# A two-layer graph network: zero writes moved ahead of the table rows, sums cleared by GpSimd, whole-row sort steps, second normalization in three parts

### Which function is being tuned?

```python
# gnn: Wh = x @ W.T (8 heads x 32), e = leaky_relu(e_left[src] + e_right[dst])
alpha = softmax of e over the edges (and the self loop) of each dst
out = segment_sum(Wh[src] * alpha, dst)
# ffn: the same with h = x @ W_gat (4 heads x 4), then
scores = layernorm(agg).mean over heads; top 2 of 4; w = softmax(top scores)
out = sum over e of g[e] * (gelu(x @ W1[e] + b1[e]) @ W2[e] + b2[e])
# both
x = x + gnn(layernorm(x)); x = x + ffn(layernorm(x))
```

### Which lines change?

SyncE writes the zeros before the table rows, each write of a tile group split into rows 0 to 111 and 112 to 124. GpSimd clears most of the sums early (`BODY` from column 3360 of 13600). Row sort steps inside a partition act on whole rows of 1024 keys where they acted on halves. The second normalization is computed in parts of 20, 20 and 10 tiles as chunks of the combination end; ScalarE takes VectorE's two copies of each tile, and the two buffers that the combination loads into move, as the projection is now written beside it.

```diff
+LN_PARTS = [0, 20, 40, 50]
...
-        WS = [part[0][:, k * XL * D:(k + 1) * XL * D].rearrange("p (t d) -> p t d", t=XL) for k in range(2)]
-        CTB = [part[0][:, (2 + k) * XL * D:(3 + k) * XL * D].rearrange("p (t d) -> p t d", t=XL) for k in range(2)]
+        WS, CTB = ([LOOP[:, FO[3] + k * XL * D:FO[3] + (k + 1) * XL * D].rearrange("p (t d) -> p t d", t=XL) for k in ks] for ks in ((0, 1), (2, 3)))
...
+                sp.wait_ge(zeros_set, 1)
+                for gat in (GNN, FFN):
+                    ct = cont_table[gat]
+                    for t in range(0, TILES, 5):
+                        in_two(sp, ct[NT * t:NT * (t + 5), :].rearrange("(p t) w -> p t w", p=NT), ZT[0:NT, :, 0:gat.W], zeros_written)
...
                 def table_rows(i, r):
...
-                sp.wait_ge(zeros_set, 1)
-                for gat in (GNN, FFN):
-                    ct = cont_table[gat]
-                    for t in range(0, TILES, 5):
-                        sp.dma_start(ct[NT * t:NT * (t + 5), :].rearrange("(p t) w -> p t w", p=NT), ZT[0:NT, :, 0:gat.W]).then_inc(zeros_written, 16)
...
+            pool.memset(BODY[:, SETUP_END:TILES * GNN.W], 0.0).then_inc(body_cleared, 1)
             pool.memset(TBS[GNN][:, :, :, :, :], 0.0).then_inc(blocks_cleared, 1)
...
+            for t in range(2):
+                normalize_next(t)
+            for t in range(TILES):
+                keep_turned(t)
+                normalize_next(t + 2)
+                keep_projection(t)
...
+            def full_step(keys, kept, j, done, mirrored):
...
+                for h in range(2):
+                    wait(dve, half_sorted[h], 2 * done)
+                dve.tensor_tensor(klo, lo, hi, ALU.min).then_inc(half_sorted[0], 2)
+                dve.tensor_tensor(khi, lo, hi, ALU.max).then_inc(half_sorted[1], 2)
...
+                        elif j or level < ROW_BITS:
+                            full_step(KA[done % 2], KA[1 - done % 2], j, done, j == level - 1)
...
-            link(dve.memset(BODY[:, :], 0.0))
+            dve.wait_ge(body_cleared, 1)
+            link(dve.memset(BODY[:, 0:SETUP_END], 0.0))
...
+                if (c + 1) * XL in LN_PARTS:
+                    k = LN_PARTS.index((c + 1) * XL)
+                    layer_scales(k, LN_PARTS[k - 1], LN_PARTS[k], TILES + LN_PARTS[k])
```

More of the change, by code:

```diff
@@ L182, in build @@
         BTT = LOOP[:, at[2] + 640:at[2] + 640 + 96 * FFN.NB].rearrange("p (b c) -> p b c", c=96)
-        WS = [part[0][:, k * XL * D:(k + 1) * XL * D].rearrange("p (t d) -> p t d", t=XL) for k in range(2)]
-        CTB = [part[0][:, (2 + k) * XL * D:(3 + k) * XL * D].rearrange("p (t d) -> p t d", t=XL) for k in range(2)]
+        WS, CTB = ([LOOP[:, FO[3] + k * XL * D:FO[3] + (k + 1) * XL * D].rearrange("p (t d) -> p t d", t=XL) for k in ks] for ks in ((0, 1), (2, 3)))
+        assert FO[3] + 4 * XL * D <= at[1] + 4 * GNN.W
         IDX = sb("IDX", [P, ALL_SLOTS, 2], i32)
@@ L252, in build @@
         B1R = BODY[0:16, 1200:1200 + P]
+        SETUP_END = 2000 + 5 * GNN.W
         ZT = BODY[:, 2000:2000 + 5 * GNN.W].rearrange("p (t w) -> p t w", t=5)
@@ L269, in build @@
         rows_written = sem("rows_written")
+        body_cleared = sem("body_cleared")
         zeros_set = sem("zeros_set")
@@ L480, in _ @@
                     sp.dma_start(rows[n:FFN.ROWS, :], PAD[0:FFN.ROWS - n, k, :]).then_inc(rows_written, 16)
+                sp.wait_ge(zeros_set, 1)
[3 more added lines that the diff above has]
+                        in_two(sp, ct[NT * t:NT * (t + 5), :].rearrange("(p t) w -> p t w", p=NT), ZT[0:NT, :, 0:gat.W], zeros_written)
+                    n = gat.NB * P - gat.SLOTS
+                    sp.dma_start(cont_rows[gat][gat.SLOTS:gat.NB * P, :], ZT[0:n, 0, 0:gat.W]).then_inc(zeros_written, 16)
                 def table_rows(i, r):
@@ L489, in _ @@
                     table_rows(TILES // 4, r)
-                sp.wait_ge(zeros_set, 1)
-                for gat in (GNN, FFN):
-                    ct = cont_table[gat]
-                    for t in range(0, TILES, 5):
-                        sp.dma_start(ct[NT * t:NT * (t + 5), :].rearrange("(p t) w -> p t w", p=NT), ZT[0:NT, :, 0:gat.W]).then_inc(zeros_written, 16)
-                    n = gat.NB * P - gat.SLOTS
-                    sp.dma_start(cont_rows[gat][gat.SLOTS:gat.NB * P, :], ZT[0:n, 0, 0:gat.W]).then_inc(zeros_written, 16)
                 sp.wait_ge(f_sorted, 1)
@@ L666, in scatter @@
                 pool.wait_ge(cont_indexed, 1 if gat is GNN else 2)
-                pool.wait_ge(zeros_written, 16 * 22)
+                pool.wait_ge(zeros_written, 16 * 42)
                 for b in range(gat.NB):
@@ L692, in _, with rstd @@
             act.activation(B1C[:, :], BANK[:, 0, 0:EXPERTS * FB], ACT.Copy).then_inc(weights_copied, 1)
-            def rstd(k):
+            def rstd(k, t0, t1):
                 act.wait_ge(variance, k + 1)
-                act.activation(RSTD[:, :], VAR[:, :], ACT.Sqrt).then_inc(act_answer, 1)
+                act.activation(RSTD[:, t0:t1], VAR[:, t0:t1], ACT.Sqrt).then_inc(act_answer, 1)
             def normalize(phase, t, r):
@@ L852, in merge_runs @@
                 act.activation(sm[0:NT, 3:6, :, :], sm[0:NT, 0:3, :, :], ACT.Exp).then_inc(node_weights, 1)
-            rstd(0)
+            rstd(0, 0, TILES)
             act.wait_ge(scales_ready, 1)
@@ L869, in _, with normalize_next, keep_turned, keep_projection @@
             merge_runs(GNN)
[L870 to L876, removed]
+            def normalize_next(t):
+                if t in LN_PARTS[:-1]:
+                    k = LN_PARTS.index(t) + 1
+                    rstd(k, LN_PARTS[k - 1], LN_PARTS[k])
+                    act.wait_ge(scales_ready, k + 1)
+                if t < TILES:
+                    normalize(1, t, t % 2)
+            def keep_turned(t):
+                act.wait_ge(tile_turned, TILES + t + 1)
+                act.activation(XTA[:, t, :, :], BANK[:, 4 + t % 2, 0:2 * NT].rearrange("p (k n) -> p k n", k=2), ACT.Copy).then_inc(tile_copied, 1)
+            def keep_projection(t):
+                act.wait_ge(projected, TILES + t + 1)
+                act.activation(HF[0:NT, t, :], BANK[0:NT, 6 + t % 2, 0:24], ACT.Copy).then_inc(staged, 1)
+            for t in range(2):
[4 more added lines that the diff above has]
+                keep_projection(t)
             loop(FFN)
             merge_runs(FFN)
-            rstd(2)
-            act.wait_ge(variance, 4)
+            rstd(4, 0, TILES)
+            act.wait_ge(variance, 6)
             act.activation(S4[0:NT, 1, :, :], S4[0:NT, 0, :, :], ACT.Exp).then_inc(act_answer, 1)
@@ L1111, in link, with layer_scales @@
                 dve.wait_ge(dve_done, chain[0])
[L1113 to L1123, removed]
+            def layer_scales(k, t0, t1, stats):
+                dve.wait_ge(row_stats, stats)
+                mean, var, rs, nmr, stat = (v[:, t0:t1] for v in (MEAN, VAR, RSTD, NMR, STAT))
+                link(dve.tensor_tensor(mean, stat[:, :, 1], stat[:, :, 4], ALU.add))
+                link(dve.tensor_scalar(mean, mean, 0.5, None, ALU.mult))
+                link(dve.tensor_tensor(var, stat[:, :, 1], stat[:, :, 4], ALU.subtract))
+                link(dve.tensor_tensor(var, var, var, ALU.mult))
+                link(dve.tensor_scalar(var, var, 0.25, LN_EPS, ALU.mult, ALU.add))
+                link(dve.tensor_tensor(rs, stat[:, :, 2], stat[:, :, 5], ALU.add))
+                link(dve.tensor_scalar(rs, rs, 1.0 / D, None, ALU.mult))
+                link(dve.tensor_tensor(var, var, rs, ALU.add))
                 dve.sem_inc(variance, 1)
                 dve.wait_ge(act_answer, k + 1)
-                link(dve.reciprocal(RSTD[:, :], RSTD[:, :]))
-                link(dve.scalar_tensor_tensor(NMR[:, :], MEAN[:, :], -1.0, RSTD[:, :], ALU.mult, ALU.mult))
+                link(dve.reciprocal(rs, rs))
+                link(dve.scalar_tensor_tensor(nmr, mean, -1.0, rs, ALU.mult, ALU.mult))
                 dve.sem_inc(scales_ready, 1)
@@ L1171, in half_step @@
                 dve.tensor_tensor(khi, lo, hi, ALU.max).then_inc(half_sorted[h], 1)
+            def full_step(keys, kept, j, done, mirrored):
+                if mirrored:
+                    a, b = (v.rearrange("p (u n) -> p u n", n=2 << j) for v in (keys, kept))
+                    n = 2 << j
+                    lo, hi, klo, khi = a[:, :, 0:n // 2], a[:, :, n - 1:n // 2 - 1:-1], b[:, :, 0:n // 2], b[:, :, n - 1:n // 2 - 1:-1]
+                else:
+                    a, b = (v.rearrange("p (u two n) -> p u two n", two=2, n=1 << j) for v in (keys, kept))
+                    lo, hi, klo, khi = a[:, :, 0, :], a[:, :, 1, :], b[:, :, 0, :], b[:, :, 1, :]
+                for h in range(2):
+                    wait(dve, half_sorted[h], 2 * done)
+                dve.tensor_tensor(klo, lo, hi, ALU.min).then_inc(half_sorted[0], 2)
+                dve.tensor_tensor(khi, lo, hi, ALU.max).then_inc(half_sorted[1], 2)
```

(16 more changed lines are left out.)

### Where does the old version spend its time?

The page is one execution under the profiler, slowest core; times in us unless marked ns, Lnnn a source line. Parts: engine busy times, 40 slices in busy tenths (PEclk is TensorE's granted clock), DMA queues, the critical chain, the costliest instruction groups (busy, mean ns, idle before and its releaser), DMA issues.

```text
span 3501.7 us, 57492 instructions
## 1 busy us (share of the span) xinstructions
PE 2337.6 (67%) x10441; PEld 1614.0 (46%) x10441; DVE 2005.1 (57%) x5217; ACT 1160.9 (33%) x3524; POOL 1995.4 (57%) x2063
## 2 busy tenths in 40 slices
PE   2651157777777777773064888888888888888820
PEld 1430034444444444442063666666666666666620
DVE  8784546766776676666952444444444444444458
ACT  2330023333333333331032444444444444444410
POOL 0000277777777777760007777777777777777600
PEclk9565578888888888886555999999999999999955
DMA  4102444444444444442322222222222222222259
GB/s 113 34 22 87 89 136 133 134 131 137 133 130 134 138 131 134 131 125 62 102 50 48 55 52 52 52 59 56 52 52 63 52 52 55 59 52 52 46 117 261
DMA packets 250944, 312.79 MB, mean 89 GB/s; under 512 B 104908, under 2 KB 196432, under 8 KB 250698
## 3 DMA queue, kind: packets, MB, share of 16 engines
q1 hardware_dynamic: 170922, 177.20, 18.4%
q0 software_dynamic: 79808, 133.69, 17.3%
HBM read 255.31 MB, written 54.14 MB: 88 GB/s over the span
## 4 chain that ended last, share of the span: by engine, by line
POOL 28%; PE 27%; issue 13%; DVE 12%; DMA 3%; SPq 3%; ACT 2%; DVEq 1%; ACTq 1%; POOLq 0%
POOL LOOP L660 28%; PE BANK L991 16%; PE BANK L951 5%; SPq L495 2%; DVE X L1604 2%; PE BANK L1010 2%; PE BANK L961 1%; DVE FW L1364 1%; DVE RM L1366 1%; PE BANK L916 1%; DVE LOOP L1507 1%; ACTq L760 1%; DVEq L1345 1%; PE BANK L905 1%; DVE XLR L1360 1%
## 5 line engine op out<-in xcount | busy, mean ns | idle before, releaser
L660 POOL DMA_INDIRECT LOOP<-f_table,IDXB x1136 | 1118.2, 984 | 351.4 <-issue 343.5
L660 POOL DMA_INDIRECT LOOP<-g_table,IDXB x880 | 844.0, 959 | 311.3 <-issue 271.4
L991 PE MATMUL BANK<-LOOP 128*128 128x96 f32 (+1 forms) x4032 | 946.2, 367 | 72.4 <-DVE LOOP L1350 49.6
L991 PEld LDWEIGHTS BANK<-LOOP 128*128 128x128 f32 x4032 | 665.7, 208 | 279.1 <-issue 146.3
L1360 DVE SCALAR_TENSOR_TENSOR XLR<-XS 32x256 f32<-32x256 f32 (+1 forms) x126 | 53.0, 420 | 730.9 <-ACT XS L799 730.9
L769 ACT ACTIVATE LOOP<-BANK 32x24 f32<-32x24 f32 (+1 forms) x1008 | 268.0, 272 | 543.4 <-PE BANK L991 531.5
L1000 PE MATMUL BANK<-BODY,LOOP 128*128 (+1 forms) x1088 | 397.5, 486 | 0.0
L761 ACT ACTIVATE LOOP<-ERS 125x12 bf16 (+1 forms) x1008 | 218.5, 217 | 415.4 <-issue 378.0
L1350 DVE TENSOR_TENSOR LOOP<-LOOP,BANK 125x24 f32 x568 | 100.2, 176 | 411.9 <-ACT LOOP L769 346.5
L1337 DVE TENSOR_TENSOR LOOP<-LOOP,BANK 128x512 f32<-128x512 f32 x440 | 296.7, 674 | 0.2 <-ACT LOOP L812 0.2
L951 PE MATMUL BANK<-LOOP 125*64 125x256 bf16 x1320 | 218.7, 283 | 52.3 <-ACT LOOP L761 32.1
(11 more groups left out here) (262 smaller groups left out, 2861.2 us busy)
## 6 DMA issues: line engine op xcount, KB each, us to landing
LOOP<-local_rows SPq DMA_DIRECT2D x126, 512.0 KB
y_rows<-ELR SPq DMA_DIRECT2D x68, 375.0 KB
LOOP<-f_table,IDXB POOLq DMA_INDIRECT x1136
BODY<-y_rows SPq DMA_DIRECT2D x18, 896.0 KB
LOOP<-g_table,IDXB POOLq DMA_INDIRECT x880
cont_table<-BODY SPq DMA_DIRECT2D x10, 664.1 KB
g_table<-LOOP SPq DMA_DIRECT2D x50, 128.9 KB
LOOP<-y_rows SPq DMA_DIRECT2D x7, 896.0 KB
```

The lines of the kernel that those rows point to most:

```text
L660: pool.indirect_dma_start(out=R[gat][:, a.r, k, s, 0:gat.W0], out_offset=None, in_=table[gat], in_offset=bass.IndirectOffsetOnAxis(ap=IDXB ...
L991: last = pe.matmul(BANK[:, op_bank(gat, s), 0:n], S[:, s % 4, k, :], rows, start=(k == 0), stop=(k == 1))
```

### How fast was the old version?

| what | value |
| --- | --- |
| time, median of 3 runs | 3494.62 us (3492.88 to 3497.18) |
| the profiled execution: its time, its span | 3503.5 us, 3501.7 us |
| busy in the span: PE, DVE, ACT, POOL | 2337.6, 2005.1, 1160.9, 1995.4 us |
| chain of waits: SPq L495, of the span's first 420 us | 16.1% |
| starts of four half-row sort operations in a row (L1170, L1171) | 13.37, 13.70, 14.04, 14.38 us |
| one whole-row sort operation (L1181), 128x512 | 691 ns mean |
| second normalization, one tile: ACT normalize (L702), DVE copies (L1520, L1525) | 600, 419, 183 ns mean |
| the same stretch: PE product of one tile (L916), starts of three | 0.67 us at 1767.77, 1768.93, 1770.08 |
| DVE memset of 1200 columns (L1539) | 1.06 us |

### What was expected?

The prediction took list set-up, clearing of the sums and second normalization as the serial stretches bounding the kernel where the change acts; 58 - 5 + 9 + 37 = 99 us off gave 3396 us, between 3372 and 3425.

### Faster or slower?

Change in run time: -2.2%.

The changed kernel takes 3419.31 us (median of 4 runs, 3414.75 to 3424.01) against 3495.9 us before (median of 4, 3492.88 to 3508.21). The ratio is 0.9778, 95% interval 0.9762 to 0.9794. The profiled execution took 3424.01 us with a span of 3421.9 us. The runs further down were timed beside other executions of the kernel before, with medians of 3488.73 and 3488.64 us; each of their ratios is against its own.

What follows compares the result with a forecast made beforehand.

Steps and rivals of the forecast that it cites:

- The zeros: List set-up: with zero writes gone from behind the sort, the first gather starts near 307, not 365.30; 58 us off.
- The stall: Early zeros: ScalarE stalls near 73 when it needs its first staging buffer back; 5 us charged, which the sort inherits.
- SyncE would be free near 71 us: Zeros going out at about 36, ahead of the table rows: 7.4 MB, judged from the split load of X.
- The clearing: Clearing of the sums: GpSimd takes 10240 columns in about 9.4 us, VectorE's memset shrinks to 3360; 9 us off the path.
- The sort: Row sort steps: two whole-row operations take about 1.33 us against 1.34 for a step of half operations; worth nothing.
- The normalization: Second normalization: 40 of 50 tiles run beside the combination, 1.35 us a tile, last part ends near 1786; 37 us off.
- The way to slower: Zero writes take twice 71.5 us, ScalarE and sort stall 106, normalization keeps only 20 of 37 us; 3513 us; slower 0.03.

### Why the sum came out high but inside its range

The forecast was 3396 us, 3372 to 3425, and 3419 was measured: a gain of 77 us for 99 forecast. The main cause of the gain is the faster zero writes. In the kernel before, they kept SyncE from 288 to 359.5 us, between the sort and the store of its rows. With the writes split but left in that place the kernel took 3454.6 us against 3488.7, 34 us less; split and moved ahead of the table rows it took 3450.3; moved but not split it took 3486.2, and nothing was gained. The forecast looked for this gain in the new place and used the split only to reckon how long the writes would take there; the split at the old place gives most of it.

The rest is the clearing, 9.5 us by the traces, and the overlapped normalization, 30 us. With the 38 us of the zeros these are 78, and the loops gave back 5 in the traces. That leaves 73, where 77 was measured; the sum closes no better, since the 38 is against 3488.7 and the 77 against 3495.9 us in other executions of the same kernel.

**The zeros, 58 us less a stall of 5.** Both terms were mis-sized, and the direction was right. The forecast took VectorE's 62.9 us of waiting for list rows for one wait that ended at 369.5 us, and so had VectorE ready near 307. The 62.9 us is a sum over several list blocks; the wait before the first was 58.6 us, as two lines of VectorE's timeline before show (start us, length us, what, idle before it):

```profile
310.41 0.15 DVE L1282 TENSOR_SCALAR CIDX<-C 128x1 int32<-128x1 f32 x1
...
369.58 0.15 DVE L1294 TENSOR_SCALAR C<-TCOL 128x1 f32<-128x1 f32 x1 [58.60 <-DMA LOOP<-g_dst_rows,CIDX]
```

VectorE's own chain was done at 310.6, the gather could have started near 311.5 (an estimate, from the 1.0 us between the two after the change), and 54 us was to be had. The stall was forecast as 5 us and ScalarE stalled 7.8; the last whole-row step of the sort began 8.1 us later than in the profiled execution of before (289.9 for 281.8). 54 less 8 is the 46 us that the traces show.

That execution of the kernel before took 3503.5 us, 15 more than the 3488.7 that is the median of thirteen others. In another one, of 3489.3 us, TensorE's clock stayed full past 100 us. Against that one the kernel with the zeros alone moved and split has its last whole-row step 19 us later (288.9 for 270.1) and its first gather 35 us earlier (318.7 for 353.6); its timed gain is 38 us. The forecast took the sort's end from one trace as a fixed time, where it moves by 12 us between these two. It also put nothing on the clock: with the split writes left in place, where ScalarE does not stall on them and the clock stayed full past 100 us, that step began at 270.5 and the first gather at 319.1. So moving the split writes brought the gather forward by only 0.4 us in these profiles: what left the path behind the sort came back as a later sort.

That SyncE would be free near 71 us was close: 73.5. The forecast does not say how 71 follows from the load of X, 6.4 MB in 20 transfers and 21.55 us; by the 7.4 MB it would be 61 and by the 42 transfers 81, so part of this is luck. The split is what made it possible. With the same writes moved but unsplit, SyncE was busy until 107.8 and ScalarE stalled 40.4 us. Unsplit, the DMA engines were about a third busy at 130 GB/s; split, nearly all were busy at 316 GB/s.

The Trainium skill, DMA: Bandwidth & Descriptors, in the section on why a DMA increments its semaphore by 16, states that a transfer uses the largest number of engines up to 16 that divides the slowest dimension of both its access patterns. By that rule, an estimate from this page, 125 rows go to 5 engines and 112 to 16. The busy shares of 0.32 (5 of 16 would be 0.31) and 0.95 agree.

**The clearing, 9 us.** Right by the traces; no run made this change alone. VectorE's memset went from 11.40 to 2.86 us, the part of it on the chain of waits from 11.40 to 1.86. From the first gather of list rows to the first gather of the first loop it is 71.3 to 73.5 us in the six profiles in which VectorE clears all the sums, and 64.0 and 61.0 in the two in which GpSimd clears most of them. GpSimd's part took 8.65 us where 9.4 was estimated. As the forecast thought possible, VectorE's first casts were held meanwhile, 12.38 us instead of 3.80, and the idle time before the weights arrived took that up: 10.58 us became 1.15.

The Trainium skill, SBUF — State Buffer, in "Who interferes with whom", says that VectorE in a two-port mode, which a cast can enter, and GpSimd take one port pair exclusively: whoever issues first has it for the whole instruction, and the other is blocked. The trace agrees that the casts were blocked: the cast of 5 columns ended at 14.40 us, GpSimd's last memset at 14.37. But it was blocked through two memsets that began after it, at 3.12 and 11.69, and not for one instruction alone; whether it ran in a two-port mode no run shows.

**The sort, nothing.** Wrong in the step; the time shows no loss. A whole-row step was put at 1.33 us against 1.34 for four half operations; it measured 1.43. The four operations of a half-row step belong to two independent halves and follow each other every 0.34 us, while a whole-row step must wait for the end of the one before: 0.13 us stand between 21.29, where the second operation ends, and 21.42. Over 53 such steps VectorE lost 4.8 us. No run changed the step alone, but VectorE then waits for ScalarE anyway, 17.0 us in the changed kernel and 20.3 us in the kernel with half-row steps and the same early zeros, which takes up the loss.

**The normalization, 37 us.** The forecast had the first 40 of 50 tiles run beside the combination, at 1.35 us a tile on ScalarE. The mechanism was right, the rate was not. Tiles 20 to 39 started when their scales were ready, 1691.7, and ran beside the last two chunks; but a tile took 1.58 us, so by an estimate from these times 5 of them came behind the last chunk, which ended at 1714.8. How 1.35 came about is not said: the three operations of a tile add up to 1.20 us in the rows of before, and to 1.87 with the 0.67 us product. The timeline of the changed kernel shows the round of a tile:

```profile
1700.08 0.19 ACT L889 ACTIVATE LOOP<-BANK 125x24 f32<-125x24 f32 x1 [0.64 <-PE BANK L935]
1700.17 0.37 ACT L885 ACTIVATE BODY<-BANK 128x250 f32<-128x250 f32 x1
1700.43 0.60 ACT L707 ACTIVATE LOOP<-X,NMR,RSTD 125x256 f32<-125x256 f32 x1
1700.59 0.92 PEld L935 LDWEIGHTS BANK<-WF,BODY 128*125 128x125 f32 x4 [0.46 <-ACT BODY L885]
1700.59 1.04 PE L935 MATMUL BANK<-WF,BODY 128*125 128x24 f32 x4
...
1701.67 0.19 ACT L889 ACTIVATE LOOP<-BANK 125x24 f32<-125x24 f32 x1 [0.64 <-PE BANK L935]
```

ScalarE copies the turned tile, normalizes the next but one, and then waits 0.64 us for the product, which lasts 1.04 us from its first pass; the 0.67 us that the forecast used was only what the chain of waits counted of it. TensorE in turn waits 0.46 us for the copy. The thirty tiles from number 20 on, at 0.23 us more each, are the 7 us by which the term came out low (29.8 for 37). With the normalization in one part behind the whole combination, the kernel took 3466.2 us: by the profiles the tiles alone cost 21 us more on ScalarE than before, and the overlap brings 52 back. Between the first part and the second ScalarE stood for 17.6 us, waiting for scales; smaller parts were not tried.

**The way to slower**, by which the more numerous writes would take twice as long and stall ScalarE for 106 us, did not come. Its mechanism did where the writes were moved unsplit: at their old pace in the new place they stalled ScalarE for 40.4 us, and the last whole-row step of the sort began 43 us later (324.7 for 281.8).

### What carries over to other kernels?

Before moving a slow transfer, ask how many DMA engines it keeps busy: here a split of 125 rows into 112 and 13 was worth 34 us where the transfer stood, the move alone nothing, and both together 38, 4 us more that are not clear of noise. Ask also what the transfer will stall in its new place: here the sort's last whole-row step began 18 us later with the split writes moved than with them left in place, by one profile of each, and the move brought the next gather forward by only 0.4 us. Read a waiting time of a group as a sum, and look up the single wait that lies on the path before it is put into a forecast. When work moves to an engine that runs in order, add up its round trip with the engine it waits for, not the lengths of its own operations, and check whether the overlap pays for the slower round.

### What did the runs show of the hardware?

TensorE's granted clock in the set-up differs between executions of one program: it fell from full (2.4 GHz) to half (1.2 GHz) near 74 us in one, and stayed full until past 100 us in another, after the same work on TensorE up to there. ScalarE spends four operations on a tile of the projection; by the 37 and 25 operations that it ran in 20 us, a tile takes about 2.2 us at the full clock and 3.2 us at half. Since VectorE's sort across partitions waits for ScalarE behind 24 such tiles, its end moves by 12 us (270.1 and 281.8). In all five profiles with early zeros the clock fell while TensorE stood still, for 3.9 to 40.1 us, behind ScalarE's stall; in one of three without early zeros it fell near 74 us with no such gap. In the second normalization TensorE stood at half the clock, before (1766 to 1822 us) and after (1645 to 1675 and 1693 to 1740). Why it falls when it does, these runs do not show.
